# The first attention group of a batch moves into the step before, y is turned ahead of sim, A and u behind K

## The chip, the cores and the metric

The kernel runs on one core of a Trainium2 chip. Its time is the time on the device in microseconds (us), the median of several runs. The engines are TensorE (PE in the rows), VectorE (DVE), ScalarE (ACT), GpSimd (POOL) and SyncE (SP), which issues the DMAs.

## The reference

A decoder block in float32 on `x` of 32 batches × 256 tokens × 512 and a context of the same size, three residual stages:

```python
x = x + attn(layernorm(x))          # 16 heads of 32, causal, q = k = v = the normalised x
x = x + xattn(layernorm(x), ctx)    # e = layernorm(x)
x = x + ffn(layernorm(x))           # y = layernorm(x)

# xattn
Sim  = (e @ w1)[:, :, None] + (ctx @ w2)[:, None, :] + einsum('bid,bjd->bij', e * w3, ctx) + b_sim
A    = softmax(Sim, axis=2);  hq = einsum('bij,bjd->bid', A, ctx)
hc   = einsum('bi,bid->bd', softmax(max(Sim, axis=2)), e)      # one row for a batch
out  = concat([e, hq, e * hq, e * hc]) @ W_qv + b_qv

# ffn, x_prev = x shifted by one token
xr = mu_r * x + (1 - mu_r) * x_prev;  xk = mu_k * x + (1 - mu_k) * x_prev
out = sigmoid(xr @ W_r.T) * (square(relu(xk @ W_k.T)) @ W_v.T)
```

## The kernel before

The five engines' programs are written out by hand, each in its own order, and joined by semaphores. A loop over `i` runs the stages of four batches at once: in step `i`, `pre` works on batch p = i+1 (load and normalise x, transpose it to xT, scores of group 0), `att` on n = i, `xa` (cross attention) on m = i−1 and `ffn` on l = i−2. Steps −1, 0 and 1 and the steps 31, 32 and 33 are written out with the stages that have a batch; steps 2 to 30 are a loop in hardware (29 rounds of the same instructions).

Attention goes by four groups of four heads. `score_passes(n, g)` puts the scores of a group into `ps_scores` (four banks of PSUM), ScalarE takes the exponential into `probs` (`exp_scores`), POOL zeroes what the causal mask hides (`mask`), and TensorE multiplies with the values (`value_blocks`), 24 matmuls of 64 columns into the bank of `pv{g}`; VectorE divides by the sum in `scale_values`. There is one `ps_scores` and one `probs`, so a group's exponential must wait for the value blocks of the group before.

All other products use the remaining four banks of PSUM, T0, T1, D0 and D1. The table `FILLS` lists for each bank which products fill it in a step and in which order; `claim` waits until the fill before was drained, and `fill_number` works out the semaphore's value. `tmp`, two scratch tiles, has such a list in `TMP_USES`. Products of precision take three passes: each operand is split into a rounded high part (`_hi`, ScalarE) and the rest (`_lo`, VectorE or POOL), and TensorE runs high × high, high × low and low × high (`passes`). `turn` is a transpose of eight 128×128 blocks into two banks.

TensorE's order in a loop step was: sim (24 matmuls), yT, value blocks 0, the transposes of A, scores 1, u broadcast over the partitions, K (48), value blocks 1, scores 2, R (24), hq (24), value blocks 2, scores 3, V (24), value blocks 3, the features h from hq (26) and from eh = e·hq (24), eT, merged features of token tile 0 (12), cT, merged features of tile 1 (12), xT, scores 0 of the next batch. Here sim is the scores of cross attention, A its normalised softmax, u the row maximum that gives hc, and the merged features are those of e with the weights `weff` = W1 + hc·W4 that VectorE builds in each step (`merge`, `merged_lo`). Then the loop begins again.

VectorE closes a step with h0 and h1 (`add_features`, `stats_y`), the low parts of cT between them, and the moments of y; it opens the next one with `e_times_w1`, y normalised, the maximum of sim and `mix` of xk. SP's order in a step is the copy of x1 to x1b, the load of x (into `e`'s tile), of the residual x, of the context, and the two stores. The copy waits for h0 and h1, the load of x for `e_times_w1` and eT, and `scale_values` of group 0 waits for the copy.

The weights W_k, W_r and W_v must be transposed once: twelve pieces of four transposes through banks D0 and D1 (`turn_weights`, `turned_hi`, `turned_lo`), those of W_k and W_r in step −1, those of W_v in step 0 ahead of value blocks 0. Their raw rows are loaded in halves into `x1b`, `y`, `x2` and `eTf` (`load_staged`); the last two matrices of the cross attention pass through the same tiles (`staged_hi`, `staged_lo`).

## Time and profile before

| | us |
|---|---|
| median of three runs | 2067.09 (2065.5 to 2068.78) |
| the profiled run | 2069.57 |
| its span, first to last instruction | 2067.5 |
| TensorE busy | 1944.8 |
| VectorE busy | 1359.7 |
| ScalarE busy | 912.2 |
| POOL busy | 649.1 |
| mean granted clock of TensorE, share of full speed | 0.969 |

The profile shows one execution. A row of a timeline gives the start in us from the span's start, the duration, the engine, the line of the kernel, the instruction with its output and inputs and how many were merged into the row; in brackets stands how long the engine was idle before it, and for whom. Starts of matmuls are exact; their ends contain the pipeline. Helpers such as `product` or `copy` show one line for all their uses, so the tiles tell what a row is. The tile `area_c` holds cT and later aT, `area_e` ew and later eh, `area_m` xk, the context's rows and part of `weff`, `area_x` xr and hq, `area_k` the activated k and the rest of `weff`.

### The profile page before, as it was taken

What the parts mean: (1) busy time and instruction counts of PE and PEld (TensorE: products, weight loads), DVE (VectorE), ACT (ScalarE), POOL (GpSimd) and SP (SyncE); (2) the same over time, 40 slices, a digit from 0 to 9 for tenths busy, and PEclk for the clock granted to TensorE, in tenths of its full rate; (3) what the DMA queues carried; (4) which work ended last, traced back from release to release, by engine and by line L of the source; (5) the groups of instructions that cost most, each with busy time, mean ns of one, the idle gap of its engine ahead of it and who ended that gap; (6) DMA issues with size and microseconds to landing.
All of it is one profiled execution on the core that took longest, in us unless ns stands there. A gap on an engine that the chain in (4) does not pass through costs nothing. (4 is left out here: it accounts for less than half of the span.)

```text
span 2067.5 us, 37392 instructions
## 1 busy us (share of the span) xinstructions
PE 1944.8 (94%) x13424; PEld 1727.7 (84%) x13424; DVE 1359.7 (66%) x2867; ACT 912.2 (44%) x1587; POOL 649.1 (31%) x690
## 2 busy tenths in 40 slices
PE   5689999999999999999999999999999999999987
PEld 4678888888888888888888888888888888888876
DVE  2466676676676676676676667666667667667664
ACT  2343445444445444345444345544444544434532
POOL 2223233323333333333332333332323332333321
PEclk7689999999999999999999999999999999999989
DMA  5101011111011111011111011111101111101100
GB/s 193 41 32 37 35 51 41 51 41 47 24 51 41 50 41 51 25 46 46 46 41 51 30 41 51 41 51 41 43 28 51 41 51 41 51 20 51 36 16 21
DMA packets 44084, 92.04 MB, mean 45 GB/s; under 512 B 3488, under 2 KB 3488, under 8 KB 44064
## 3 DMA queue, kind: packets, MB, share of 16 engines
q1 hardware_dynamic: 43744, 91.24, 12.3%
q0 software_dynamic: 320, 0.53, 0.1%
q8 instruction: 13, 0.21, 0.0%
q14 instruction: 7, 0.06, 0.0%
HBM read 58.20 MB, written 16.78 MB: 36 GB/s over the span
## 5 line engine op out<-in xcount | busy, mean ns | idle before, releaser
L344 POOL TENSOR_SCALAR_AFFINE_SELECT probs<-probs 128x512 f32<-128x512 f32 x256 | 175.1, 708 | 592.0 <-ACT probs L431 592.0
L431 ACT ACTIVATE probs<-ps_scores,neg_shift 128x1536 f32<-128x1536 f32 x128 | 197.9, 1546 | 150.7 <-PE ps_scores L905 150.7
L924 PEld LDWEIGHTS T<-xn,probs 128*128 128x128 f32 x1536 | 188.5, 200 | 15.9 <-issue 13.5
L924 PE MATMUL T<-xn,probs 128*128 128x64 f32 x1536 | 188.3, 282 | 12.7 <-POOL probs L344 12.7
L403 ACT ACTIVATE eTf<-T 128x512 f32<-128x512 f32 x64 | 34.9, 595 | 350.0 <-PE T L844 350.0
L924 PE MATMUL D<-xn,probs 128*128 128x64 f32 x1536 | 183.7, 277 | 4.6 <-POOL probs L344 3.1
L924 PEld LDWEIGHTS D<-xn,probs 128*128 128x128 f32 x1536 | 181.7, 196 | 5.2 <-issue 3.4
L852 PE MATMUL D<-wqv_hi,area_x 128*128 128x512 f32 x512 | 169.9, 393 | 0.0
L852 PE MATMUL D<-wqv_hi,area_e 128*128 128x512 f32 x512 | 162.9, 389 | 0.0
L403 ACT ACTIVATE area_k<-tmp 128x512 fp32r<-128x512 f32 x128 | 80.8, 631 | 179.3 <-DVE tmp L668 174.3
L394 POOL TENSOR_TENSOR area_e<-tmp,area_e 128x512 fp32r<-128x512 f32 x64 | 81.2, 1291 | 236.4 <-ACT area_e L403 236.4
L762 DVE TENSOR_TENSOR area_x<-D,area_x 128x512 fp32r<-128x512 f32 x32 | 22.1, 692 | 156.4 <-ACT area_x L403 156.4
L351 POOL TENSOR_TENSOR x<-x,y 128x512 f32<-128x512 f32 x64 | 95.5, 1493 | 89.5 <-DVE y L663 89.5
L668 DVE SCALAR_TENSOR_TENSOR tmp<-wqv,hc 128x512 f32<-128x512 f32 x128 | 122.3, 997 | 0.1
L901 PE MATMUL ps_scores<-xT 32*128 32x256 f32 x1024 | 97.0, 450 | 25.6 <-ACT xT L403 25.2
L812 DVE TENSOR_SCALAR tmp<-eTf,w_col 128x256 f32<-128x256 f32 x64 | 23.6, 413 | 147.2 <-ACT eTf L403 147.2
L852 PEld LDWEIGHTS D<-wqv_hi,area_x 128*128 128x128 f32 x512 | 97.1, 190 | 20.5
L852 PEld LDWEIGHTS D<-wqv_hi,area_e 128*128 128x128 f32 x512 | 96.1, 188 | 19.9
L852 PE MATMUL T<-area_m,wkT_hi 128*128 128x256 f32 x512 | 103.0, 302 | 6.6 <-DVE area_m L605 2.5
L378 POOL TENSOR_TENSOR area_m<-ctx_sb,area_m 128x512 fp32r<-128x512 f32 x64 | 106.2, 1679 | 2.7
L852 PE MATMUL D<-wqv_lo,area_x 128*128 128x512 f32 x256 | 101.1, 395 | 0.0
L852 PE MATMUL T<-area_c,area_e 128*128 128x256 f32 x768 | 100.7, 288 | 0.0
(175 smaller groups left out, 4921.4 us busy)
## 6 DMA issues: line engine op xcount, KB each, us to landing
e<-in_x SPq DMA_DIRECT2D x32, 512.0 KB, 3.4
ctx_sb<-in_ctx SPq DMA_DIRECT2D x32, 512.0 KB, 3.3
x_res<-in_x SPq DMA_DIRECT2D x32, 512.0 KB, 4.3
x1b<-x SPq DMA_DIRECT2D x32, 512.0 KB, 2.9
out<-x SPq DMA_DIRECT2D x64, 256.0 KB, 2.0
wqv<-in_L_xattn_W_qv SPq DMA_DIRECT2D x4, 512.0 KB, 7.8
x1b<-in_L_ffn_W_k SPq DMA_DIRECT2D x1, 512.0 KB, 4.3
y<-in_L_ffn_W_k SPq DMA_DIRECT2D x1, 512.0 KB, 6.7
```

The lines of the kernel that those rows point to most:

```text
L344: last = pool.affine_select(out=diag, in_=diag, compare_op=ALU.is_ge, fill=0.0, base=0, pattern=[[0, R], [1, P]], channel_multiplier=-1)
L351: pool.tensor_tensor(x2[:, t, :], x2[:, t, :], y[:, t, :], ALU.add).then_inc(out_ready, 1)
L378: last = pool.tensor_tensor(c_rows[1][:, t, :], ctx_sb[:, t, :], c_rows[0][:, t, :].bitcast(F32), ALU.subtract)
L394: pool.tensor_tensor(ewT[1][:, 2 * h:2 * h + 2, :], half(tmp[h][:]), ewT[0][:, 2 * h:2 * h + 2, :].bitcast(F32), ALU.subtract)\
L403: return act.activation(dst, src, ACT.Copy)
L431: act.activation(probs[:], ps_scores[:, :, 0:3 * P], ACT.Exp, bias=neg_shift[:], scale=SCALE)\
L668: dve.scalar_tensor_tensor(tmp[c % 2][:], wqv4[:, c, :], hc[:, c:c + 1], wqv1[:, c, :], ALU.mult, ALU.add).then_inc(f_ready["weff"], 1)
L762: dve.tensor_tensor(hqT[1][:, 2 * h:2 * h + 2, :], half(ps[bank][:]), hqT[0][:, 2 * h:2 * h + 2, :].bitcast(F32), ALU.subtract)
L812: last = dve.tensor_scalar(half(tmp[1][:])[:, c % 2, :], eTf[:, c, :], w3_col[:, c:c + 1], w2_col[:, c:c + 1], ALU.mult, ALU.add)
L852: yield pe.matmul(dst, lhs[x], rhs[w], start=start and n == 0, stop=stop and n == 2)
L901: pe.matmul(ps_scores[:, r, 0:S], rows[:, 0:P], rows, start=True, stop=True)
L924: last = pe.matmul(dst[:, at:at + 2 * HD], probs[:, r, cols], head(k, g * R + r), start=k == 0, stop=k == t)
```

## The change

Group 0 of a batch leaves the step of its batch: its exponential, mask and value blocks, and the scores of group 1, are issued at the end of the step before, behind cT. xT moves ahead of the eh features, scores 0 behind eT, and the merged features of both tiles follow one another. yT is turned ahead of sim; the transposes of A stand behind K and value blocks 2, u behind scores 3; value blocks 3 stand ahead of V. TensorE's order in a loop step becomes: yT, sim, value blocks 1, scores 2, K, value blocks 2, A, scores 3, u, R, hq, value blocks 3, V, h from hq, xT, eh features, eT, scores 0, merged features, cT, value blocks 0, scores 1.

The other engines follow. POOL masks groups 1, 2 and 3 and, last, group 0 of the next batch. ScalarE takes the exponential of group 0 behind the high parts of ew, and copies xT before eT. VectorE normalises x and takes the statistics of e before the merges, computes `e_times_w1` as soon as e is there, scales group 0 behind y, and splits cT behind the moments of y. The sums for hc use `tmp` as scratch, no longer y. The fills are dealt out anew over the four banks.

The weights go through banks D1 and T1: the four pieces of W_k in step −1 around scores 0, those of W_r in step 0 ahead of value blocks 1, those of W_v behind scores 2. The rounded b_qv, on which SP's loads in step 0 wait (`b_hi`), is made behind the pieces of W_r. A one-column copy on ScalarE at the very start is new. The numbers of instructions are otherwise the same. Cut to its core, without the rewritten helpers for the weights:

```diff
@@ -48,6 +48,5 @@
-    "T0": [("sim", "xa"), ("aT", "xa"), ("k0", "ffn"), ("r1", "ffn"), ("v0", "ffn"), ("eT0", "att"), ("cT0", "att"),
-           ("xT0", "pre")],
-    "T1": [("yT0", "ffn"), ("pv1", "att"), ("hq1", "xa"), ("pv3", "att"), ("eT1", "att"), ("cT1", "att"),
-           ("xT1", "pre")],
-    "D0": [("yT1", "ffn"), ("r0", "ffn"), ("pv2", "att"), ("h0", "xa")],
-    "D1": [("pv0", "att"), ("ub", "xa"), ("k1", "ffn"), ("hq0", "xa"), ("v1", "ffn"), ("h1", "xa")],
+    "T0": [("sim", "xa"), ("k0", "ffn"), ("aT", "xa"), ("v0", "ffn"), ("xT0", "pre"), ("eT0", "att"), ("cT0", "att")],
+    "T1": [("yT1", "ffn"), ("ub", "xa"), ("hq0", "xa"), ("v1", "ffn"), ("xT1", "pre"), ("eT1", "att"),
+           ("cT1", "att")],
+    "D0": [("pv1", "att"), ("k1", "ffn"), ("r1", "ffn"), ("pv3", "att"), ("h0", "xa"), ("pv0", "pre")],
+    "D1": [("yT0", "ffn"), ("pv2", "att"), ("r0", "ffn"), ("hq1", "xa"), ("h1", "xa")],
@@ -59,3 +58,12 @@
-TMP_USES = [("xk", "ffn", "xk", 2, 2), ("xr", "ffn", "xr", 2, 2), ("ka", "ffn", "ka", 2, 2), ("eh", "xa", "eh", 2, 2),
-            ("weff", "xa", "weff", C, C), ("ew", "att", "ew", 2, 2)]
-SETUP_FILLS = {"D0": 6, "D1": 6}
+TMP_USES = [("xk", "ffn", "xk", 2, 2), ("xr", "ffn", "xr", 2, 2), ("ka", "ffn", "ka", 2, 2), ("hc", "xa", "hc", C, C),
+            ("eh", "xa", "eh", 2, 2), ("weff", "xa", "weff", C, C), ("ew", "att", "ew", 2, 2)]
...
+def setup_fills(bank, i):
+
+    if bank not in TURN_BANKS or (bank == "T1" and isinstance(i, int) and i < 0):
+        return 0
+    return TURNS // len(TURN_BANKS)
...
@@ -358 +371 @@
-                    mask(n, 0)
+                    mask(n, 1)
...
-                    mask(n, 1)
+                    mask(n, 2)
...
-                    mask(n, 2)
+                    mask(n, 3)
@@ -386 +399 @@
-                    mask(n, 3)
+                    root("e", n)
@@ -391 +403,0 @@
-                    root("e", n)
@@ -396,0 +409,2 @@
+                if "pre" in on:
+                    mask(p, 0)
...
@@ -477,9 +488,0 @@
-                if first_step:
-                    act.wait_ge(small_loaded, 7 * 16)
-                    copy(b_pair[:], x1[:, 0, :]).then_inc(b_hi, 1)
-                    copy(per_row[:], x_res[:, 0, 0:P]).then_inc(b_hi, 1)
-                if "att" in on:
-                    exp_scores(n, 0)
-                if first_step:
-                    turned_hi(1)
-                    turned_hi(2)
@@ -490,0 +494,8 @@
+                if "att" in on:
+                    exp_scores(n, 1, "pv0", i - 1)
+                if first_step:
+                    for t in range(C, 2 * C):
+                        turned_hi(t)
+                    act.wait_ge(small_loaded, 7 * 16)
+                    copy(b_pair[:], x1[:, 0, :]).then_inc(b_hi, 1)
...
@@ -494,4 +504,0 @@
-                if "xa" in on:
-                    wait_filled(act, "sim", i)
-                    act.wait_ge(neg_max_ready, m + 1)
-                    sim_exp(0)
@@ -500,0 +508,2 @@
+                if "ffn" in on:
+                    split_hi("xk", xkT, l, i)
@@ -501,0 +511,3 @@
+                    wait_filled(act, "sim", i)
+                    act.wait_ge(neg_max_ready, m + 1)
+                    sim_exp(0)
@@ -502,0 +515,5 @@
+                if "att" in on:
+                    exp_scores(n, 2, "pv1", i)
+                if first_step:
+                    for t in range(2 * C, 3 * C):
+                        turned_hi(t)
...
@@ -512 +534,4 @@
-                    exp_scores(n, 1)
+                    exp_scores(n, 3, "pv2", i)
+                if first_step:
+                    for name in split_whole:
+                        staged_hi(name)
...
@@ -532,3 +547,0 @@
-                if "att" in on:
-                    exp_scores(n, 3)
-                if "xa" in on:
...
+                if "pre" in on:
+                    for h in range(2):
+                        wait_filled(act, f"xT{h}", i)
+                        copy(xT[:, 2 * h:2 * h + 2, :], half(ps[BANK[f"xT{h}"]][:]))\
+                            .then_inc(drained[BANK[f"xT{h}"]], 1)
+                if isinstance(i, int) and i == -1:
+                    turned_hi(0)
+                    turned_hi(1)
@@ -544,0 +563,2 @@
+                    if first_step:
+                        act.wait_ge(w_split, 2)
@@ -562 +581,0 @@
-                    psum_hi("cT", cT, cT_hi, i)
@@ -564,4 +583,4 @@
-                    for h in range(2):
-                        wait_filled(act, f"xT{h}", i)
-                        copy(xT[:, 2 * h:2 * h + 2, :], half(ps[BANK[f"xT{h}"]][:]))\
-                            .then_inc(drained[BANK[f"xT{h}"]], 1)
+                    if "att" in on:
+                        exp_scores(p, 0, "pv3", i)
+                    else:
+                        exp_scores(p, 0, None, None)
@@ -569 +588,4 @@
-                    turned_hi(0)
+                    turned_hi(2)
+                    turned_hi(3)
+                if "att" in on:
+                    psum_hi("cT", cT, cT_hi, i)
...
@@ -647 +667 @@
-                wait_filled(dve, f"pv{g}", n)
+                wait_filled(dve, f"pv{g}", n if g else n - 1)
...
-                if "xa" in on:
-                    dve.wait_ge(normed["e"], TT * (m + 1))
-                    e_times_w1(0)
@@ -700,0 +730,4 @@
+                if "att" in on:
+                    scale_values(n, 0)
+                if "ffn" in on:
+                    mix("xk", l, i)
@@ -702 +734,0 @@
-                    e_times_w1(1)
@@ -707,4 +739 @@
-                    mix("xk", l, i)
-                if first_step:
-                    turned_lo(1)
-                    turned_lo(2)
+                    split_lo("xk", xkT, l)
...
+                if "att" in on:
+                    scale_values(n, 1)
+                if first_step:
+                    for t in range(2 * C, 3 * C):
+                        turned_lo(t)
@@ -723 +757,6 @@
-                    split_lo("xk", xkT, l)
+                    mix("xr", l, i)
+                    split_lo("xr", xrT, l)
+                    for h in range(2):
+                        dve.wait_ge(f_ready["ka"], 2 * l + h + 1)
+                        bank = BANK[f"k{h}"]
+                        dve.tensor_tensor(tmp[h][:], ps[bank][:], tmp[h][:], ALU.mult).then_inc(drained[bank], 1)
@@ -725 +764,3 @@
-                    scale_values(n, 0)
+                    scale_values(n, 2)
+                if "ffn" in on:
+                    split_lo("ka", kaT, l)
...
+                if "pre" in on:
+                    dve.wait_ge(x_loaded, 16 * (p + 1))
+                    layernorm_stats("x", x_in, p)
+                if isinstance(i, int) and i == -1:
+                    normalise("x", lambda t: xn[:, t, 0:D], lambda t: x_in[:, t, :], p)
+                    for t in range(C):
+                        turned_lo(t)
+                if first_step:
+                    for nth, name in enumerate(split_whole):
+                        staged_lo(nth, name)
...
+                    wait_tmp(dve, "hc", i)
@@ -744,14 +792,2 @@
-                        dve.tensor_tensor_reduce(half(y[:, c // 2, :])[:, c % 2, :], eTf[:, c, :], batt, ub_rsum[:], 0.0, ALU.mult, ALU.add,
...
+                        dve.tensor_tensor_reduce(half(tmp[c // 2][:])[:, c % 2, :], eTf[:, c, :], batt, ub_rsum[:],
+                                                 0.0, ALU.mult, ALU.add, hc[:, c:c + 1]).then_inc(hc_ready, 1)
...
-                    scale_values(n, 2)
+                    scale_values(n, 3)
+                    dve.wait_ge(x_res_loaded, 16 * (n + 1))
+                    wait_drained(dve, "pv2", i)
+                    wait_drained(dve, "pv3", i)
+                    for t in range(TT):
+                        last = dve.tensor_tensor(x1[:, t, :], x1[:, t, :], x_res[:, t, :], ALU.add)
+                    last.then_inc(x1_done, 1)
+                if "pre" in on and "att" in on:
+                    wait_filled(dve, "pv3", i)
+                    normalise("x", lambda t: xn[:, t, 0:D], lambda t: x_in[:, t, :], p)
+                if "att" in on:
+                    dve.wait_ge(x1_done, n + 1)
+                    layernorm_stats("e", x1, n)
...
@@ -807,0 +838,3 @@
+                    dve.wait_ge(normed["e"], TT * (n + 1))
+                    e_times_w1(0)
+                    e_times_w1(1)
...
@@ -832,3 +853,0 @@
-                if "att" in on:
-                    psum_lo("cT", cT, cT_hi, 2, n, i)
-                if "xa" in on:
@@ -837,0 +857,2 @@
+                if "att" in on:
+                    psum_lo("cT", cT, cT_hi, 2, n, i)
...
@@ -959,0 +984,3 @@
+                if "ffn" in on:
+                    pe.wait_ge(normed["y"], TT * (l + 1))
+                    turn("yT", lambda t, c: y[:, t, c * P:(c + 1) * P], i)
@@ -970,3 +996,0 @@
-                if "ffn" in on:
-                    pe.wait_ge(normed["y"], TT * (l + 1))
-                    turn("yT", lambda t, c: y[:, t, c * P:(c + 1) * P], i)
@@ -974 +998,2 @@
-                    turn_weights(2)
+                    for t in range(C, 2 * C):
+                        turn_weights(t)
@@ -976,12 +1001,5 @@
-                    value_blocks(n, 0)
...
-                if "att" in on:
-                    score_passes(n, 1)
-                if "xa" in on:
-                    broadcast_u()
+                    value_blocks(n, 1, i)
+                    score_passes(n, 2)
+                if first_step:
+                    for t in range(2 * C, 3 * C):
+                        turn_weights(t)
@@ -1001,2 +1019,12 @@
-                    value_blocks(n, 1)
-                    score_passes(n, 2)
+                    value_blocks(n, 2, i)
...
+                    for j in range(TT):
...
+                if "att" in on:
+                    score_passes(n, 3)
+                if "xa" in on:
+                    broadcast_u()
@@ -1019,2 +1047 @@
-                    value_blocks(n, 2)
-                    score_passes(n, 3)
+                    value_blocks(n, 3, i)
@@ -1025,2 +1051,0 @@
-                if "att" in on:
-                    value_blocks(n, 3)
@@ -1034,0 +1060,7 @@
+                if "pre" in on:
+                    pe.wait_ge(normed["x"], TT * (p + 1))
+                    turn("xT", lambda t, c: xn[:, t, c * P:(c + 1) * P], i)
+                if isinstance(i, int) and i == -1:
+                    turn_weights(0)
+                    turn_weights(1)
+                if "xa" in on:
@@ -1036,2 +1068,2 @@
-                    for t in range(TT):
-                        features(t, ehT, lambda c: parts(wqv3, ALL, c, ALL), False)
+                    feature_half(0)
+                    feature_half(1)
@@ -1040,0 +1073,7 @@
+                if "pre" in on:
+                    wait_drained(pe, "xT0", i)
+                    wait_drained(pe, "xT1", i)
+                    score_passes(p, 0)
+                if isinstance(i, int) and i == -1:
+                    turn_weights(2)
+                    turn_weights(3)
@@ -1044 +1083,2 @@
-                    features(0, eT, lambda c: parts(weff[c], ALL, 0, ALL), True)
+                    merged_features(0)
+                    merged_features(1)
@@ -1048,2 +1087,0 @@
...
-                if "pre" in on:
-                    wait_drained(pe, "xT0", i)
-                    wait_drained(pe, "xT1", i)
-                    score_passes(p, 0)
-                if isinstance(i, int) and i == -1:
-                    turn_weights(1)
+                    value_blocks(p, 0, i)
+                    score_passes(p, 1)
```

## Rows read from the trace of the kernel before

**Rows 1.** The page, busy us, share of the span and count of each engine.

```profile
PE 1944.8 (94%) x13424; PEld 1727.7 (84%) x13424; DVE 1359.7 (66%) x2867; ACT 912.2 (44%) x1587; POOL 649.1 (31%) x690
```

**Rows 2.** Waits of TensorE: waiting tile, releaser, us in total, times, longest.

```profile
PE T L844 <- DVE a L720: 28.3, 31, 2.9
PE ps_scores L901 <- ACT xT L403: 25.2, 31, 0.8
```

**Rows 3.** Timeline of TensorE, one step: start, us, instructions [idle before].

```profile
1000.87 1.03 PE L844 MATMUL T<-ident,xn 128*128 128x128 f32 x8
...
1002.72 0.71 PE L901 MATMUL ps_scores<-xT 32*128 32x256 f32 x8 [0.82 <-ACT xT L403]
...
1003.59 3.13 PE L852 MATMUL T<-area_c,area_e 128*128 128x256 f32 x24
1006.55 0.60 PE L844 MATMUL T<-ident,y 128*128 128x128 f32 x4
...
1007.43 2.79 PE L924 MATMUL D<-xn,probs 128*128 128x64 f32 x24
1011.07 0.65 PE L844 MATMUL T<-ident,a 128*128 128x128 f32 x4 [0.85 <-DVE a L720]
1011.65 0.71 PE L901 MATMUL ps_scores<-xT 32*128 32x256 f32 x8
...
1012.86 0.68 PE L946 MATMUL D<-ident,u 128*128 128x128 f32 x4 [0.27 <-DVE x L651]
1013.69 0.50 PE L852 MATMUL T<-area_m,wkT_hi 128*128 128x256 f32 x2
```

**Rows 4.** Timeline of TensorE, later in that step.

```profile
1019.54 2.79 PE L924 MATMUL T<-xn,probs 128*128 128x64 f32 x24
1022.26 0.71 PE L901 MATMUL ps_scores<-xT 32*128 32x256 f32 x8
...
1054.85 1.03 PE L844 MATMUL T<-ident,e 128*128 128x128 f32 x8
```

**Rows 5.** Timeline of TensorE, a longer step.

```profile
886.34 1.11 PE L844 MATMUL T<-ident,a 128*128 128x128 f32 x4 [0.85 <-DVE a L720]
...
941.50 0.71 PE L901 MATMUL ps_scores<-xT 32*128 32x256 f32 x8 [0.82 <-ACT xT L403]
```

**Rows 6.** Timeline of VectorE, end of the step of rows 4.

```profile
1060.00 1.27 DVE L598 TENSOR_TENSOR area_c<-T,area_c 128x512 fp32r<-128x512 f32 x2
1062.29 0.69 DVE L819 TENSOR_TENSOR x<-D,x1b 128x512 f32<-128x512 f32 x1 [1.02 <-PE D L852]
...
1064.15 0.17 DVE L620 TENSOR_SCALAR var_y<-moments_y 128x2 f32<-128x2 f32 x1
...
1065.36 1.00 DVE L625 TENSOR_SCALAR y<-x,moments_y,rstd_y 128x512 f32<-128x512 f32 x2
```

**Rows 7.** Timeline of ScalarE, then of POOL, the same stretch.

```profile
1057.58 1.15 ACT L403 ACTIVATE area_e<-tmp 128x512 fp32r<-128x512 f32 x2
...
1058.29 2.54 POOL L394 TENSOR_TENSOR area_e<-tmp,area_e 128x512 fp32r<-128x512 f32 x2 [7.30 <-ACT area_e L403]
...
1066.75 1.35 POOL L344 TENSOR_SCALAR_AFFINE_SELECT probs<-probs 128x512 f32<-128x512 f32 x2 [1.66 <-ACT probs L431]
```

**Rows 8.** Timeline of TensorE in steps 0 and 1.

```profile
60.71 5.35 PE L924 MATMUL T<-xn,probs 128*128 128x64 f32 x24 [3.15 <-POOL probs L344]
...
117.65 0.77 PE L1033 MATMUL D<-b_pair,per_row 128*128 128x512 f32 x1
```

**Rows 9.** The page, DMA issues: KB each, median us to landing.

```profile
x1b<-x SPq DMA_DIRECT2D x32, 512.0 KB, 2.9
```

**Rows 10.** Timeline of VectorE, from the low parts of eh to e.

```profile
1033.70 1.47 DVE L605 TENSOR_TENSOR area_e<-tmp,area_e 128x512 fp32r<-128x512 f32 x2
...
1051.10 1.00 DVE L625 TENSOR_SCALAR e<-x,moments_e,rstd_e 128x512 f32<-128x512 f32 x2 [0.90 <-POOL rstd_e L336]
```

**Rows 11.** Timeline of VectorE in step 32.

```profile
1985.90 2.80 DVE L625 TENSOR_SCALAR y<-x,moments_y,rstd_y 128x512 f32<-128x512 f32 x2 [0.65 <-POOL rstd_y L336]
```

250 lines of the change are left out of this document (107 added, 143 removed).

## The prediction

> **What bounds the kernel now.** I read the busy times first. TensorE works 94% of the span, VectorE 66% [rows 1], so only what makes TensorE wait, or leaves it at the lower clock, can give time back. In the list of waits two pairs recur in nearly every step: TensorE waits for VectorE's normalised `a` before the transposes of A, and for ScalarE's copy of xT before the scores of group 0 [rows 2]. The timeline of one loop step shows what each costs [rows 3]. The step repeats every 61.22 us (1002.72 to the same scores at 1063.94). I compare starts, not busy times, because a matmul's own duration contains pipeline latency:
> - xT to scores 0: 1000.87 to 1002.72 is 1.85 us. Eight transposes cost 0.88 without a wait (yT, 1006.55 to 1007.43), at best 0.80 for the longer rows. Lost: about 1.05.
> - value blocks 0 to the transposes of A: 1007.43 to 1011.07 is 3.64; the same blocks of group 1 take 2.72 (1019.54 to 1022.26) [rows 4]. Lost: 0.92.
> - A's four transposes take 0.58 to the next start against 0.44 (half of yT): 0.14. The scores behind them take 1.21 until u starts, against 0.87 (1002.72 to 1003.59): 0.34. u takes 0.83 until K, against 0.44: 0.39.
>
> So a step loses 2.84 us, and holds 61.22 − 2.84 = 58.38 us of pure TensorE work. The change neither adds nor removes a matmul, so 58.38 is the floor of a step.
>
> **Clock.** Some steps are longer. Scores 0 at 941.50 follow the A transposes at 886.34 by 55.16 us, where plain steps have 1063.94 − 1011.07 = 52.87; in that step the transposes last 1.11 instead of 0.65, the length at the lower level (1.2 instead of 2.4 GHz) [rows 5, 3]. I found six such steps among 29: two 2.3 us and four 0.8 to 0.9 us longer, 8.0 us together, each beginning at or just behind the 0.85 us wait for `a`, never behind the 0.82 us wait for xT.
>
> **Part by part, in a loop step.**
> 1. Waits removed. Between xT and scores 0 now lie the eh features (24 matmuls, over 5 us) and eT: they hide ScalarE's 1.1 us copy. A's transposes stand behind K and value blocks 2, some 8 us more cover for `a`. 1.05 + 0.92 go.
> 2. The short pieces. A, scores 3, u and R still follow one another closely, each with waits and register sums. Their losses of 0.14, 0.34 and 0.39 come right behind a stall, when TensorE's queue is empty. Between 0 and all 0.87 remains; I take 0.3, since the waits behind them (x1 drained, `a`) are gone and only issue remains.
> 3. The new wait. y is now turned first. Behind the last merged feature lie cT (0.80), value blocks 0 (2.72) and scores 1 (0.87): cover of 4.39. VectorE takes h1 at 1062.29, 0.20 after TensorE went on to xT (1062.09, one step after 1000.87), and finishes var_y at 1064.32 [rows 6]. Then the two low parts of cT (1.27), moved behind the moments, stand ahead of y, and 0 to 0.4 us for the head of the loop (an estimate: in the old kernel y starts 1.04 us after var_y, at 1065.36, with one VectorE instruction, a half of e·w1, between; 1.04 less its 0.7). y takes 1.00. With this, y is normalised at 1066.6 to 1067.0, plus 0.1 to TensorE; the cover ends at 1062.09 + 4.39 = 1066.48. The new wait is 0.2 to 0.6; I take 0.5. Queued behind it are yT, sim and everything else on TensorE; ScalarE waits for yT with `prev`.
> 4. Value blocks 0 need mask 0. eT starts at 1054.85 [rows 4]. ScalarE ends the high parts of ew at 1058.73, then exponentiates; POOL ends the low parts at 1060.83, then masks in 1.35 [rows 7], so until 1062.2. TensorE gets there after eT, scores 0, 24 merged features and cT: 1054.85 + 7.24 (to 1062.09, with its eT and cT) + 0.87 = 1062.96. Free, with 0.75 in hand. Were that cover gone, each us would cost 30.
> 5. Exp 1 and mask 1 cost 3.15 from the end of scores to the value blocks (the gap at 60.71 [rows 8]); yT and sim cover 3.84. Free. D0 must be drained by `scale_values(0)`, 0.66 behind y: free.
> 6. K needs xk split. From yT: exp 1 first on ScalarE (to about 1.3 us), four `prev` and VectorE's mixes until 4.1, the maximum of sim (filled at 3.8) until 4.9, low parts until 5.5 and 6.2. K comes at 7.4 (0.87 + 2.96 + 2.72 + 0.87). Free by over 1 us.
> 7. SP. The x input no longer waits for e·w1 in the new step, so x1b, x and x_res are issued back to back. x1b lands 2.9 us after issue [rows 9], at about 1065.9; `scale_values(0)` wants it at 1067. The others queue behind it. Free; the price if not is in the rivals.
> 8. VectorE before eT. V now follows value blocks 3, so `gate` and the merges shift. In the old trace e is ready 52.10 − 35.17 = 16.9 us (1035.17 to 1052.10) after the low parts of eh, waits included [rows 10]; the work itself is 14. In the new order eh is split 6.5 us behind the first hq matmul, so e is ready at 20.5. TensorE reaches eT after hq, value blocks 3, V, h, xT and eh features: 2.87 + 2.72 + 5.6 + 6.0 + 0.8 + 5.45 = 23.4. Free by about 3 us.
>
> POOL only permutes masks; e·w1 (1.6 us) is done before the step ends, in VectorE's idle time.
>
> **Sum of the loop.** The xT loss goes 29 times (1.05 × 29 = 30.5), the others 30 times (1.79 × 30 = 53.7); the new wait and the remnant come 30 times (0.8 × 30 = 24.0): 60.2 us. Of the 8.0 us of low clock I take half, 4: its place of origin goes, but a new wait stands behind the same kind of light matmuls. Bounds of the loop: 2.64 × 30 + 8 = 87 at best; at worst, wait 0.7 and remnant 0.87, (2.84 − 1.57) × 30 = 38 with the clock as now.
>
> **Start.** Weights of wv are turned before value blocks 0 in the old kernel; now the groups begin at once and weights fill the gaps of 3.15 us. I walked it with durations at the low clock (value blocks 5.35, scores 1.9, four weight pieces 4.5): value blocks 3 begin near 55 instead of 60.71 [rows 8]. The load of wv waits for `b_hi`, which now stands behind the second matrix, and value blocks 1 for VectorE's queue with the same; both are in this number. Batch 1's group 0 and scores 1 are then done inside step 0, step 1 has no K to hide mask 2 (3.15 again), and h starts near 110 instead of 117.65. By the end of the prologue that is 10 us; between 3 and 16.
>
> **End.** Without a next batch, yT in step 32 has only cT for cover and waits some 4 us, as sim and y together waited before; A and u come behind K: 0.5 us lost.
>
> Total: 60.2 + 4 + 10 − 0.5 = 73.7 us. The profiled span is 2067.5, its run 2069.57, the median 2067.09, so the sum gives a span of 1993.8 and a time of about 1993.
>
> **A rule of the pages, weighed.** In step 32 of the old trace the two halves of y take 2.80 us instead of 1.00, while POOL subtracts eT's low parts [rows 11]. The Trainium skill, page "SBUF — State Buffer", section "Who interferes with whom", says that such a VectorE instruction and a GpSimd one exclude each other for a whole instruction. The row agrees. It speaks against putting y on the critical path. In the loop POOL's next work, mask 1, needs scores 1, which end with the cover, so nothing overlaps y.
>
> **Rivals.**
> - A: y meets POOL all the same, because mask or root slip. Each y then costs 1.8 us more (2.80 − 1.00), 30 × 1.8 = 54: time 2047. For: the row of step 32. Against: POOL's order and the 1.5 us of exp ahead of mask 1.
> - B: the low clock. The new wait comes behind value blocks and scores; if it drops the clock each step, at 0.8 to 2.3 us, 24 to 69 us go, and the 4 counted: 2021 to 2066. For: the six steps. Against: a wait of 0.5 is shorter than 0.82, which never did.
> - C, slower: VectorE, not TensorE, arrives last at eT. If gates, merges (0.7 to 1.2 us each beside POOL) and the ScalarE exchanges make e later than reckoned by over 3 us, TensorE waits; from 3 + 2.5 us on (the whole gain of (60 + 14) / 30 a step) the kernel is slower. At 6.5 us late, 30 × 3.5 = 105 − 74: 2098. For: 44 us of VectorE work in 61 and a nearly unbroken queue from hq to eT. Against: 3 us in hand.
> - D: the three loads delay x1b, each adding 2.9: scale 0, mix and K slip by up to 2 us: 2050.
> - E: nothing of it shows, because waits move only (2067).
>
> **Chances.** Forecast 0.70 (own range 1976 to 2012), A 0.04, B 0.09, C 0.08, D 0.05, E 0.04. The range for 8 in 10 reaches into B: 1974 to 2030. This kernel's measurement tells 0.2% (4 us) from no change. Faster: 0.70 + 0.04 + 0.09 + 0.05 and a little of E, 0.88; same 0.04; slower 0.08.
>
> **What would show it.** Step period near 59.2 (61.22 less 2.04); no wait of TensorE for `a` or xT in the loop; a new one for y of 0.2 to 0.6 behind scores 1; none for probs, e or area_m in the loop; fewer steps at the low clock; value blocks 3 of batch 0 near 55; h of step 1 near 110. Wrong if TensorE waits over 1 us for y, or at all for e, weff or the gates.

## The result and the profile after

The changed kernel takes 1967.28 us (median of four runs, 1961.18 to 1970.58) against 2067.31 for the kernel before beside it: a ratio of 0.951 [0.948, 0.954]. That is faster, by 26 us more than I forecast (1993), and below my range (1974 to 2030). The profiled run took 1964.01 with a span of 1962.3.

The page of the changed kernel, busy times, and under it the DMA issues (KB each, median us to landing); then TensorE's waits (us in total, times, longest):

```profile
span 1962.3 us, 37391 instructions
PE 1910.6 (97%) x13424; PEld 1708.7 (87%) x13424; DVE 1357.0 (69%) x2867; ACT 925.1 (47%) x1588; POOL 617.8 (31%) x690
...
x1b<-x SPq DMA_DIRECT2D x32, 512.0 KB, 3.3
```

```profile
PE D L942 <- POOL probs L357: 11.7, 4, 3.5
PE T L865 <- DVE xn L645: 11.6, 2, 8.5
PE D L865 <- DVE y L645: 9.0, 2, 4.9
```

Both waits of [rows 2] are gone. Those left occur at most four times in the run, at its two ends; none recurs in the loop. TensorE works 97% of the span where it worked 94% [rows 1]. The new wait for y that I had forecast did not come. The timeline of TensorE over one loop step answers [rows 3] and [rows 4] (start, duration, instructions):

```profile
1004.28 1.03 PE L865 MATMUL T<-ident,ctx_sb 128*128 128x128 f32 x8
1005.16 2.79 PE L942 MATMUL D<-xn,probs 128*128 128x64 f32 x24
1007.88 0.71 PE L919 MATMUL ps_scores<-xT 32*128 32x256 f32 x8
...
1008.75 0.65 PE L865 MATMUL D<-ident,y 128*128 128x128 f32 x4
...
1024.62 0.61 PE L865 MATMUL T<-ident,a 128*128 128x128 f32 x4
1025.15 0.71 PE L919 MATMUL ps_scores<-xT 32*128 32x256 f32 x8
...
1026.02 0.71 PE L964 MATMUL T<-ident,u 128*128 128x128 f32 x4
1026.48 0.48 PE L873 MATMUL D<-wrT_hi,area_x 128*128 128x512 f32 x1
...
1067.22 0.65 PE L865 MATMUL D<-ident,y 128*128 128x128 f32 x4
```

From yT to the same yT is 1067.22 − 1008.75 = **58.47 us**, and all 29 rounds of the loop agree within 0.02. The floor that I had worked out was 58.38. No bracket stands behind yT: TensorE has no idle time before it. VectorE's timeline of that stretch answers [rows 6]:

```profile
1004.48 0.69 DVE L707 TENSOR_TENSOR x<-D,x1b 128x512 f32<-128x512 f32 x1 [1.30 <-PE D L873]
...
1006.34 0.17 DVE L640 TENSOR_SCALAR var_y<-moments_y 128x2 f32<-128x2 f32 x1
1006.42 1.28 DVE L618 TENSOR_TENSOR area_c<-T,area_c 128x512 fp32r<-128x512 f32 x2
1007.62 1.00 DVE L645 TENSOR_SCALAR y<-x,moments_y,rstd_y 128x512 f32<-128x512 f32 x2
```

var_y ends 2.23 us after TensorE went on to cT (1006.51 − 1004.28), just as I had read it from the old trace. But the low parts of cT start 0.08 after var_y starts, and y starts 1.20 after they do. Nothing is left of the 0 to 0.4 us that I had added for the head of the loop. y ends at 1008.62, 0.13 before TensorE takes it. That is no slack: where TensorE does wait for y it also takes it 0.13 to 0.14 after its end (experiment 4), so y is just in time, to about 0.01 us. In the old trace the idle time that I had read as the head of the loop ends in nothing that the profile shows (`issue`):

```profile
1003.46 0.75 DVE L679 CUSTOM_DVE_ANT_0 a<-e,w_row,b_sim_col 128x512 f32<-128x512 f32 x1 [0.36 <-issue]
```

In the new order the head of the loop lies behind the low parts of cT, which keep VectorE busy for 1.28 us. That this hides it is my reading; no run tests it.

**Where the 105.2 us of span (2067.5 − 1962.3) come from.** These are the two profiled runs; the medians differ by 100.0. The removed waits give 29 × 1.05 + 30 × 1.79 = 84.2, less 30 × 0.09 that remain (58.47 − 58.38): 81.5. The low clock in the loop, 8.0 us before, is gone: no step is longer. By the start of yT in step 2 the kernel is 12.9 us ahead: it starts at 131.68, and the same amount of work would be done at 144.5 in the old order (scores 0 start at 140.08, and they, value blocks 0 and scores 1 take 4.46). From the end of the merged features of step 31 to the end of the span, 82.9 us remain where 85.2 did: 2.3. Together 104.7; 0.5 is not attributed.

### The profile page after: what moved, and what is told of

Its sections match the earlier page's. It is cut to its first block, busy times and chain, and to the rows that moved or that the text cites. A ratio compares the mean times of both kernels' runs of the same rounds, so it can differ in the third digit from the quotient of the medians.

```text
span 1962.3 us, 37391 instructions
## 1 busy us (share of the span) xinstructions
PE 1910.6 (97%) x13424; PEld 1708.7 (87%) x13424; DVE 1357.0 (69%) x2867; ACT 925.1 (47%) x1588; POOL 617.8 (31%) x690
## 4 chain that ended last, share of the span: by engine, by line
PE 96%; DVE 1%; POOL 1%; ACT 1%; issue 0%; POOLq 0%; DVEq 0%; ACTq 0%
PE D L873 43%; PE T L873 21%; PE D L942 18%; PE T L865 6%; PE ps_scores L919 4%; PE ps_scores L923 1%; PE D L865 1%; PE T L964 1%; PE D L1058 1%; ACT probs L443 0%; POOL probs L357 0%; DVE y L645 0%; DVE wrT_lo L601 0%; DVE xn L645 0%; POOL area_e L406 0%
## 5 line engine op out<-in xcount | busy, mean ns | idle before, releaser
L942 PE MATMUL D<-xn,probs 128*128 128x64 f32 x3072 | 370.3, 279 | 15.2 <-POOL probs L357 11.7
L942 PEld LDWEIGHTS D<-xn,probs 128*128 128x128 f32 x3072 | 366.5, 198 | 16.7 <-issue 12.5
L417 ACT ACTIVATE area_m<-tmp 128x512 fp32r<-128x512 f32 x128 | 80.9, 632 | 206.6 <-DVE tmp L688 191.2
L406 POOL TENSOR_TENSOR area_e<-tmp,area_e 128x512 fp32r<-128x512 f32 x64 | 81.5, 1297 | 293.7 <-ACT area_e L417 293.7
L873 PE MATMUL T<-wvT_hi,area_k 128*128 128x512 f32 x512 | 166.5, 396 | 0.0
L873 PE MATMUL D<-wrT_hi,area_x 128*128 128x512 f32 x512 | 166.0, 395 | 0.0
L349 POOL TENSOR_TENSOR rstd_e<-var_e,neg_half 128x2 f32<-128x2 f32 x32 | 35.9, 1123 | 394.4 <-DVE var_e L640 394.4
L707 DVE TENSOR_TENSOR x<-D,x1b 128x512 f32<-128x512 f32 x64 | 44.3, 692 | 122.1 <-PE D L873 122.1
L873 PEld LDWEIGHTS T<-wvT_hi,area_k 128*128 128x128 f32 x512 | 96.2, 188 | 19.5
L873 PEld LDWEIGHTS D<-wrT_hi,area_x 128*128 128x128 f32 x512 | 96.2, 188 | 19.2
L417 ACT ACTIVATE area_c<-T 128x512 fp32r<-128x512 f32 x96 | 53.8, 595 | 125.2 <-PE T L865 125.2
```

Of the source, the lines that this page charges most:

```text
L349: pool.tensor_tensor(rstd[n][:], var[n][:], neg_half[:], ALU.pow).then_inc(rstd_done[n], 1)
L406: pool.tensor_tensor(ewT[1][:, 2 * h:2 * h + 2, :], half(tmp[h][:]), ewT[0][:, 2 * h:2 * h + 2, :].bitcast(F32), ALU.subtract)\
L417: return act.activation(dst, src, ACT.Copy)
L707: dve.tensor_tensor(x2[:, t, :], ps[BANK[f"h{t}"]][:], x1b[:, t, :], ALU.add)\
L873: yield pe.matmul(dst, lhs[x], rhs[w], start=start and n == 0, stop=stop and n == 2)
L942: last = pe.matmul(dst[:, at:at + 2 * HD], probs[:, r, cols], head(k, g * R + r), start=k == 0, stop=k == t)
```

## The experiments

Each edit is made in the changed kernel, unless it says "the kernel before". Ratios are to the kernel before on the same chip.

### 1. The kernel before, with A behind scores 1

```diff
@@ TensorE, kernel before
-                    (the transposes of A)
                 if "att" in on:
                     score_passes(n, 1)
+                    (the transposes of A)
```

> The kernel before with one edit on TensorE alone: scores 1 go ahead of the transposes of A. Sum-of-losses theory (the one of my prediction, each wait worth its own length): the 0.85 us wait for a goes, the step falls from 61.22 to about 60.2, the low-clock steps vanish with it, time 30 to 38 us shorter (2030 to 2037). Rival (the wait is handed on): u, the next product, is put into the bank of value blocks 0, which VectorE drains only at 1012.71 behind the low parts of xk; A and scores 1 together are done at 1011.6, so u waits 1.2 us instead of 0.27 and starts at the same 1012.86. Step 61.2, time the same within 5 us, a wait of about 1.2 us for VectorE's x before u, and low-clock steps remain.

Measured: 2059.77 us, ratio 0.997 [0.995, 0.998]. Timeline of TensorE, and its waits:

```profile
1005.54 0.68 PE L946 MATMUL D<-ident,u 128*128 128x128 f32 x4 [1.14 <-DVE x L651]
```

```profile
PE D L946 <- DVE x L651: 34.1, 30, 1.1
```

The wait for `a` is gone from the list, but it is only handed on: u, next in line, waits 1.14 us for its bank, which VectorE drains in `scale_values` (the x of the row). The normal step is 61.21, as before. The gain of 7.6 us matches the 8.0 of low clock: all steps are alike, where six were longer [rows 5]. So cover for `a` alone brings nothing but that; u has to move as well.

### 2. The kernel before, with xT ahead of the last merged features

```diff
@@ TensorE, kernel before
+                    turn("xT", ...)
                     features(1, eT, ..., True)
-                    turn("xT", ...)
```

> The kernel before with one edit on TensorE alone: xT is turned ahead of the last twelve merged features, so ScalarE's copy is hidden and scores 0 need no wait. Sum-of-losses theory: 1.05 us a step go, 30 us in all, time about 2036, step 60.2. Rival (handed on): yT stood 5.68 us behind the last feature and y is ready 4.3 to 4.4 us behind it; with xT and the wait gone from there the cover is 3.83, so a new wait of 0.5 us for y appears; the maximum of sim comes later against yT by 0.5 us and makes the wait for a longer by as much. Step 60.7 to 61.2, time 0 to 15 us shorter.

Measured: 2168.71 us, ratio 1.049 [1.048, 1.051]: slower. The step takes 64.85 us. Timeline of TensorE (idle before in brackets):

```profile
1041.83 1.16 PE L844 MATMUL T<-ident,xn 128*128 128x128 f32 x8 [1.32 <-DVE area_c L598]
...
1050.61 0.65 PE L844 MATMUL T<-ident,y 128*128 128x128 f32 x4 [0.94 <-DVE y L625]
...
1056.01 0.65 PE L844 MATMUL T<-ident,a 128*128 128x128 f32 x4 [1.68 <-DVE a L720]
```

The wait for xT's copy (0.82) is gone. Two new ones stand in its place, and the wait for `a` has grown from 0.85 to 1.68. xT uses the banks that cT filled just before, so it waits until VectorE has split cT. Neither expectation had this. Behind it y and `a` come late, because TensorE reaches them sooner and VectorE does not. The waits add 2.3 of the 3.64 us by which the step is longer. The clock goes with them: behind the wait for `a` it falls in every step (0.51 from 1057.30 to 1060.70), and u lasts 1.19 instead of 0.68.

```profile
1057.80 1.19 PE L946 MATMUL D<-ident,u 128*128 128x128 f32 x4 [0.21 <-DVE x L651]
```

The new order of the fills, and the place of `y` and `a` on VectorE, are what the change needs to move xT at all.

### 3. yT behind sim again

```diff
@@ TensorE
-                    turn("yT", ...)
                     (sim)
+                    turn("yT", ...)
```

> The changed kernel with one part undone: TensorE runs sim first and turns y behind it, in every step; nothing else is altered. In the changed kernel the step is 58.47 us and yT starts 0.13 us after y is normalised, without a wait. Theory (cover): with 2.96 us more cover y has 3 us in hand, but prev, mix and the low parts of xk start about 1.9 us later (prev is held by the exponential of group 1 until then, not by yT), end at about 1017.0 where K now starts at 1016.13 and they end at 1015.5; since K takes its halves one by one TensorE waits 0.2 to 0.9 us before K, the step is 58.6 to 59.3, the time 0 to 25 us longer, less some 3 us won in step 32, where sim hides part of the wait for y (4.95 us). Rival (order of y carries part of the gain in full): K waits over 1.5 us each step, the time grows by 45 us or more. Second rival (nothing hangs on it): step 58.47, time the same or 3 us shorter.

Measured: 1986.55 us, ratio 0.961 [0.959, 0.963]. TensorE's waits, its timeline, then ScalarE's and VectorE's:

```profile
PE T L873 <- DVE area_m L625: 19.7, 30, 2.5
```

```profile
1026.11 0.50 PE L873 MATMUL T<-area_m,wkT_hi 128*128 128x256 f32 x2 [0.59 <-DVE area_m L625]
...
1025.76 0.20 ACT L485 ACTIVATION_READ_ACCUMULATOR a<-T,neg_max 128x1 f32 x1
...
1024.76 1.28 DVE L625 TENSOR_TENSOR area_m<-tmp,area_m 128x512 fp32r<-128x512 f32 x2
```

With sim first, y has three more us of cover, but K waits 0.59 us, and the step is 59.16. The profile puts the wait down to the low parts of xk, as I had expected. It is another: K's first matmul asks for the first half of xk alone, and that half ends at 1025.44 (0.68 after 1024.76). K also fills bank T0, which holds sim until ScalarE's second exponential has read it, and that ends at 1025.96. In all 29 steps K starts 0.15 behind the end of that instruction, as u in [rows 3] starts 0.15 behind VectorE (1012.86, 1012.71). So the order of y counts through a longer chain: yT first starts ScalarE's `prev`, VectorE's mixes and, behind them, the maximum of sim and the exponentials earlier. It is worth 19 us of the 100.

### 4. y made later, by one and by two instructions

```diff
@@ allocations
+        late = sb("late", [P, 2, 6])      # 48 bytes a partition, ahead of eTf
@@ VectorE, between the moments of y and cT
+                    for k in range(1):        # 2 in the second version
+                        dve.bn_stats(late[:, k, :], x2[:, k, :])
                     psum_lo("cT", cT, cT_hi, 2, n, i)
```

> The changed kernel with one superfluous VectorE instruction (statistics of one token tile of x2 into a scratch tile, 0.69 us in the rows of stats_y) between the moments of y and the low parts of cT, so y is normalised 0.6 to 0.7 us later. Theory: y is ready only about 0.1 us before TensorE wants it, so TensorE now waits 0.5 to 0.6 us for y in each of 30 steps; step 59.0 to 59.1, time 15 to 19 us longer. If the low clock comes with such a wait behind value blocks and scores, some steps are 0.8 to 2.3 us longer on top. Rival (slack that the rows do not show, 0.7 us or more): no wait, step 58.47.

> The changed kernel with two extra bn_stats of 0.69 us each, into a scratch tile, between the moments of y and the low parts of cT, so y comes 1.38 us later in each of 31 steps. Theory (the wait alone): with one extra statistics y was waited for 0.53 us, so here 1.22, and the step is 59.47 + 0.69 = 60.2 us; 29 x 0.69 = 20 us over the version with one, a time near 2017. Rival (low clock, my rival B): a wait of this length behind the light matmuls of the scores brings the clock down, as the wait of 0.85 for a behind value blocks 0 did six times in the kernel before; then some steps are 0.8 to 2.3 us longer and the granted clock falls below 0.97; if all were, 2040 to 2084.

Measured: 1996.30 us, ratio 0.966 [0.964, 0.968], with one; 2019.12, ratio 0.976 [0.973, 0.979], with two. y and yT in the timelines of VectorE and TensorE, with one:

```profile
1025.72 0.99 DVE L646 TENSOR_SCALAR y<-x,moments_y,rstd_y 128x512 f32<-128x512 f32 x2
...
1026.85 0.65 PE L868 MATMUL D<-ident,y 128*128 128x128 f32 x4 [0.53 <-DVE y L646]
```

and with two, over two steps of the loop, followed by the two stretches' busy times (us; TensorE, its loads, VectorE, ScalarE, POOL; granted clock):

```profile
675.24 1.07 PE L868 MATMUL D<-ident,y 128*128 128x128 f32 x4 [1.12 <-DVE y L646]
...
736.88 0.65 PE L868 MATMUL D<-ident,y 128*128 128x128 f32 x4 [1.12 <-DVE y L646]
```

```profile
615.18:675.24 60.06, 58.94 (x418) 52.28 (x419) 42.58 (x91) 28.63 (x50) 19.14 (x21) 1.00 0.12 41
675.24:736.88 61.64, 60.52 (x419) 53.86 (x419) 42.65 (x91) 28.75 (x50) 19.15 (x21) 0.97 0.13 45
```

The step is 59.47 with one and 60.06 with two. The second instruction adds 0.59 of wait and 0.59 of step, so y has no slack: each 0.1 us that it comes later costs 3 us. The first added 1.00 to the step, 0.60 of it as time at yT; the other 0.40 was open, and experiment 6 settles it. The low clock appears in 2 of the 29 steps with a wait of 1.12 (1.58 us each), in none with 0.53. In the row at 675.24 the transposes last 1.07 instead of 0.65: behind the wait the clock is at its lower level (1.2 GHz), and the granted clock of that step is 0.97.

### 5. POOL at work beside y

```diff
@@ allocations
+        beside = sb("beside", [P, D], mybir.dt.bfloat16)      # 1024 bytes a partition, ahead of eTf
@@ POOL, ahead of its first step
+            pool.wait_ge(small_loaded, 7 * 16)
@@ POOL
                     root("y", l)
+                    pool.tensor_tensor(beside[:], w1_row[:], w1_row[:], ALU.add)
```

> The changed kernel with one extra addition of a 128x512 row on POOL into a scratch tile, right behind the root of y in each step, so that it runs while VectorE normalises y; nothing waits for its result. This is my rival A made to happen. If a POOL instruction and the two halves of y exclude each other (as y took 2.80 instead of 1.00 in step 32): POOL adds from 1007.3 to about 1008.6, y's halves end at 1008.6 to 1009.6 instead of 1008.62, TensorE waits 0.4 to 1.0 us for y in each step and 12 to 35 us are lost (1980 to 2002). If they share the port without loss: no wait and a time of 1967.

Measured: 1983.69 us, ratio 0.959 [0.956, 0.962]. Timeline of POOL, VectorE and TensorE:

```profile
1021.24 1.04 POOL L374 TENSOR_TENSOR beside<-w_row 128x512 bf16<-128x512 f32 x1
1021.60 1.42 DVE L650 TENSOR_SCALAR y<-x,moments_y,rstd_y 128x512 f32<-128x512 f32 x2
...
1023.16 0.65 PE L870 MATMUL D<-ident,y 128*128 128x128 f32 x4 [0.36 <-DVE y L650]
```

y takes 1.42 instead of 1.00, TensorE waits 0.36 for it, and the step is 58.90: 0.43 longer, 29 × 0.43 = 12.5 us in the loop. The rest of what this run lost has another cause: the added wait for small loads holds POOL up at the very start, and the first matmul starts at 14.81 instead of 8.45, and yT of step 2 at 139.64 instead of 131.68, 8.0 us later. Only the loop counts for y. The mechanism of rival A is real; its place was not taken, since POOL has nothing to do there. The wait is at the low edge of what was expected (0.4 to 1.0), because the addition is shorter than reckoned (1.04, not 1.3) and one half of y, not both, met it. The Trainium skill, page "SBUF — State Buffer", section "Who interferes with whom", calls it an exclusive lock. The rows agree as far as they go: the first half of y, which meets the addition, lasts 0.97 instead of 0.54, the second, behind it, 0.53; the end of POOL's row is too rough to say more.

The changed kernel has the same meeting in every step, at an instruction that has time: the low parts of xk, while POOL subtracts eT's low parts.

```profile
1013.53 1.99 DVE L625 TENSOR_TENSOR area_m<-tmp,area_m 128x512 fp32r<-128x512 f32 x2
...
1011.86 2.51 POOL L376 TENSOR_TENSOR eT_lo<-eTf,eT_hi 128x512 fp32r<-128x512 f32 x2
```

The first half of xk lasts 1.39 here and 0.68 in experiment 3, where POOL has ended before. K still starts 1.2 behind the end of that half.

### 6. The place of the tiles

```diff
@@ allocations
+        late = sb("late", [P, 2, 6])      # 48 bytes, unused; 64 bytes, used, in the second version
         eTf = sb("eTf", [P, C, S])
```

> The changed kernel with nothing added but an unused scratch tile of 48 bytes a partition ahead of eTf, which moves eTf and all tiles behind it (among them the operands of the matmuls) by 48 bytes. Open from the version with one extra statistics: its step grew by 1.00 us, of which the wait explains 0.60, and its matmuls of 512 columns took 395 to 401 ns where they take 389 to 397. Theory (the place of the tiles): the same durations here, a step of 58.47 + 0.4 = 58.87 us and a time 12 us over the changed kernel's 1967, near 1979. Rival (the wait does it): no difference, 58.47 and 1967.

> The version with one extra bn_stats ahead of the low parts of cT, but with its scratch tile padded to 64 bytes a partition, so that the tiles behind it move by 64 instead of 48. Theory (the place of the tiles): the matmuls keep the durations of the changed kernel, the step is 58.47 + 0.60 = 59.07 and the time 1967 + 31 x 0.6 = 1986. Rival (the wait slows the matmuls behind it): 59.47 and 1996, as with 48 bytes.

Measured: 1977.16 us, ratio 0.957 [0.955, 0.958], for the unused tile; 1994.78, ratio 0.964 [0.963, 0.966], for the late y with 64 bytes. The groups of matmuls by line and form (busy us, mean ns of one | idle), changed kernel first, then the version with the unused tile:

```profile
L873 PE MATMUL D<-wrT_hi,area_x 128*128 128x512 f32 x512 | 166.0, 395 | 0.0
L873 PE MATMUL D<-area_m,wkT_hi 128*128 128x256 f32 x512 | 93.5, 283 | 0.0
```

```profile
L874 PE MATMUL D<-wrT_hi,area_x 128*128 128x512 f32 x512 | 168.6, 400 | 0.0
L874 PE MATMUL D<-area_m,wkT_hi 128*128 128x256 f32 x512 | 91.8, 279 | 0.0
```

No instruction is added, no wait appears, and the step is 58.87: the 0.40 us of experiment 4. The matmuls of 512 columns in R, V and the features h lose 3 to 6 ns each, those of K with 256 win 4; the merged features change by −2 to 3. With 64 bytes the durations and the step (59.47) are those of 48 bytes, so the second theory's 59.07 is refuted: that the tiles move by no multiple of 64 is not the reason. The 1024 bytes of the scratch tile in experiment 5 left these durations as they were. Which distance counts, and which of the moved tiles, was not tried.

### 7. A and u ahead of K again

```diff
@@ TensorE
                     value_blocks(n, 1, i)
+                    (the transposes of A)
                     score_passes(n, 2)
+                    broadcast_u()
                     (K, value blocks 2, scores 3; without A and u)
```

The fill order of bank T0, ScalarE's copy of A and VectorE's low part of it are moved to match.

> The changed kernel with A and u put back ahead of K (A behind value blocks 1, u behind scores 2; fill order of bank T0, ScalarE's copy and VectorE's low part of A moved to match). Theory (what counts is who drains and delivers, not the wait seen before): a is ready 1.0 us after value blocks 1 end, so A waits 1.0 to 1.2 us; u fills T1, which now holds yT1 until the mix of xr, behind the exponential of group 2 and four prev: it waits about 4 us. Step 63 to 64 instead of 58.47, time 135 to 165 us longer than the changed kernel, slower than the kernel before. Rival (each wait worth what it was before, 0.92 + 0.14 + 0.34 + 0.39): step 60.3, 54 us longer than the changed kernel.

Measured: 2207.22 us, ratio 1.068 [1.066, 1.070]: slower than the kernel before. TensorE's waits, and its timeline:

```profile
PE T L964 <- DVE tmp L655: 128.2, 31, 4.2
PE T L865 <- DVE a L749: 34.3, 31, 2.8
```

```profile
1002.50 0.65 PE L865 MATMUL T<-ident,a 128*128 128x128 f32 x4 [1.05 <-DVE a L749]
...
1008.18 1.22 PE L964 MATMUL T<-ident,u 128*128 128x128 f32 x4 [4.17 <-DVE tmp L655]
```

u fills the bank that holds half of yT, and that half is free only when VectorE has mixed xr from it. VectorE's row (`tmp`, L655) ends it:

```profile
1007.26 0.86 DVE L655 SCALAR_TENSOR_TENSOR tmp<-T,mu_r_col,prev 128x256 f32<-128x256 f32 x2
```

With the banks dealt out as they are, K must stand between. I had costed A and u behind K as cover for `a` alone; the cover for this bank is the larger part. After the 4.17 us wait the clock is down in every step: from 1008.18 to 1014.29 the granted clock is 0.50, and 1.00 behind it. A step takes 66.33 in the mean ((2005.02 − 147.66) / 28, from u to u): 7.86 more, of which the two waits are 5.22; the remaining 2.6 go with the low clock. I had expected the waits only, hence a total too small.

### 8. The start: the pieces of W_v ahead of value blocks 1

```diff
@@ TensorE, step 0 (ScalarE's high and VectorE's low parts of W_v are moved alike)
-                    for t in range(C, 2 * C):      # W_r
+                    for t in range(C, 3 * C):      # W_r and W_v
                         turn_weights(t)
```

> The changed kernel with one part undone: the four pieces of W_v are turned right behind those of W_r, ahead of value blocks 1 of batch 0, instead of between scores 2 and value blocks 2 (TensorE, ScalarE and VectorE alike). Theory (the gap of 3.15 us behind scores is free room, and the load of W_v is not there yet): W_v is loaded behind b_hi (26.2) and lands near 35, so value blocks 1 start near 39.5 instead of 27.81, value blocks 2 and 3 follow by 10.1 each instead of 12.4 and 10.1; value blocks 3 start near 59.7 instead of 50.31, the time is 9 us longer (7 to 12), nothing changes from step 1 on. Rival (the prologue is bound by loads or by VectorE, not by TensorE's order): value blocks 3 within 2 us of 50.3, time the same.

Measured: 1977.79 us, ratio 0.957 [0.955, 0.958]. TensorE's timeline in step 0, changed kernel first:

```profile
27.81 5.38 PE L942 MATMUL D<-xn,probs 128*128 128x64 f32 x24 [2.98 <-DVE x L671]
...
40.20 5.38 PE L942 MATMUL D<-xn,probs 128*128 128x64 f32 x24 [0.56 <-DVE wvT_lo L601]
...
50.31 5.35 PE L942 MATMUL D<-xn,probs 128*128 128x64 f32 x24 [3.14 <-POOL probs L357]
```

```profile
37.10 0.66 PE L863 MATMUL D<-ident,x1b 128*128 128x128 f32 x2 [8.71 <-DMA y<-in_L_ffn_W_v]
...
63.75 5.35 PE L940 MATMUL D<-xn,probs 128*128 128x64 f32 x24 [3.14 <-POOL probs L357]
```

Value blocks 3 stand at 63.75 instead of 50.31, and the time is 10.5 us longer: within what was expected, but the main part is a wait of 8.71 for the DMA of W_v, since the pieces now come before their rows. Weights between the groups fill waits for exp and mask, and give the load time to arrive.

### 9. An earlier b_qv, and sim first in step 32

The wait of 2.98 in the row at 27.81 is for `scale_values(0)`, which stands on VectorE behind the rounded b_qv and the low parts of W_r.

```diff
@@ ScalarE, VectorE, step 0
+                    (b_qv rounded and split, scale_values(0))
                     (high, low parts of W_r)
-                    (b_qv rounded and split, scale_values(0))
@@ TensorE, step 32, second version only
-                    turn("yT", ...)
                     (sim)
+                    turn("yT", ...)
```

> The changed kernel with the rounded b_qv made at the head of step 0 again (ScalarE ahead of the exponential of group 1, VectorE's part and scale_values(0) ahead of the low parts of W_r). In the changed kernel value blocks 1 of batch 0 wait 2.98 us for scale_values(0) and start at 27.81, and W_v is loaded from 26.6 on. Theory: the wait goes, value blocks 1 start near 24.9, all that follows is 3 us earlier (2 to 5), W_v is there in time; time 2 to 5 us shorter. Rival (mask 1 or the weight pieces are late next, or the clock takes it back): 0 to 1 us.

> e8_b_early, and in step 32 alone TensorE runs sim ahead of yT, where no value blocks cover the wait for y (4.95 us in the changed kernel). Theory: sim fills that wait; K then waits for xk (5 us behind yT instead of 7.5), so 2 to 3 us more than e8_b_early are won: 4 to 8 us shorter than the changed kernel. Rival: K of step 32 starts at the same time, no gain over e8_b_early.

Measured: 1967.22 us (1961.95 to 1969.50), ratio 0.952 [0.951, 0.954], and 1961.52 (1960.74 to 1969.34), ratio 0.951 [0.949, 0.952]. TensorE's timeline of the first version:

```profile
24.65 2.86 PE L945 MATMUL D<-xn,probs 128*128 128x64 f32 x24 [0.30 <-PE T L868]
33.32 5.38 PE L945 MATMUL D<-xn,probs 128*128 128x64 f32 x24 [0.82 <-DVE wvT_lo L602]
43.44 5.36 PE L945 MATMUL D<-xn,probs 128*128 128x64 f32 x24 [3.14 <-POOL probs L357]
```

Value blocks 3 are 6.9 us earlier (43.44 against 50.31); by yT of step 2 4.3 are left (127.38 against 131.68), and in the profiled span 2.1 (1960.2). The medians are the same. The missing 2.2 are lost at the end, with the same waits: from cT of step 31 on this run takes 85.0 us at a granted clock of 0.87, the changed kernel 82.9 at 0.91. The second version trades the waits of step 32 for y (4.95) and of K (1.90) for one of 2.6 for the low parts of cT ahead of sim and one of 3.9 for ScalarE's `a` ahead of K: 0.6 us of span. Neither interval lies apart from that of the changed kernel (0.948 to 0.954), so neither is shown to be faster.

## Why the prediction was wrong, point by point

The direction was right, and so was the mechanism of the gain: two waits of every step go, and the start is shorter. The sum was 73.7 us where 100 (medians) to 105 (profiled spans) came. The step that failed is the new wait for y: I had it at 0.5 us in each step, and it is 0. The other terms were mis-sized to the same side; 15 for y, 6 for the remnant, 4 for the clock, 3 for the start and 3 for the end make the 31 us between 73.7 and 104.7.

- **Waits removed (1.05 and 0.92): right.** Both rows are gone. Experiments 1 and 2 add what I had not seen: moved alone, each wait is handed to the next instruction that needs VectorE.
- **New wait for y, taken at 0.5 (0.2 to 0.6): wrong, and the largest term.** It is 0; 30 × 0.5 = 15 us. The cover is 4.47 (1004.28 to 1008.75), not 4.39, since cT takes 0.88 and not 0.80. VectorE's chain from the same point to the end of y is 4.34, not 4.5 to 4.9. The larger part of the error, 0.3 of the 0.5, is the head of the loop, at which I added 0 to 0.4: I took an idle gap of the old trace for a fixed cost. But without it my terms still leave a wait of 0.2 (2.23 + 1.27 + 1.00 + 0.1 − 4.39). That part went because cT is 0.08 longer, and because I added up durations of VectorE that overlap: the low parts of cT start 0.09 before var_y ends, and y 0.08 before they end. That y is neither waited for nor early is chance, not a thing that I had seen: experiment 4 shows that from here on each 0.1 us counts.
- **Remnant of the short pieces, taken at 0.3: too large.** Scores 3 take 0.87 (1025.15 to 1026.02) and u 0.46, close to the floor's 0.44; A takes 0.53 instead of 0.44. The step as a whole is 0.09 above the floor, in which longer transposes of e and the context and shorter groups elsewhere nearly cancel; that is 6 us less than I took.
- **Clock, half of 8.0 counted: all of it went, 4 us.** The length of a wait alone does not tell: in experiment 1, with 1.14 behind scores 1 instead of 0.85 behind value blocks 0, no step was long, and with 1.12 in the changed kernel two were (experiment 4). Rival B asked for a drop at a wait of 0.2 to 0.6: with 0.53 there was none.
- **Start, taken at 10 (3 to 16): 12.9.** I had value blocks 3 of batch 0 near 55 and h of step 1 near 110; they stand at 50.31 and 105.80. I had walked all of it at the low clock, but the first value blocks take 3.17 and not 5.35, so the clock was high for a part of them. The sum is within the bounds.
- **End, taken at −0.5: +2.3.** y in step 32 waits 4.95 and K behind it 1.90; before, y, `a` and K waited 3.37, 2.89 and 0.64 there. All waits of the end sum to 13.4 us, before to 14.2; the other 1.5 us come with a granted clock of 0.91 instead of 0.88 over the stretch, which I had not counted. In the one other order tried (experiment 9) the wait for y was exchanged for others, not removed.
- **Parts 4 to 8 (mask 0, mask 1, xk, the loads, e): right.** None of them shows as a wait in the loop. What part 6 left out, harmless here, is that K also needs sim's bank (experiment 3). x1b lands 3.3 after issue instead of 2.9, without effect. Value blocks 0 start 1.12 after mask 0 ends at 1004.04 (0.75 reckoned).
- **Rival C and D** did not occur; **A** needs work on POOL behind the root of y (experiment 5).
- **The range.** My own bounds at best, 87 for the loop and 16 for the start less 0.5 at the end, give 2067 − 102.5 = 1964.5. The range stopped at 1974, because I took both gains at the favourable end for unlikely. The loop alone gave 89.5 (81.5 + 8.0), more than my 87, since its best case still held a wait of 0.2. I read the wait, the remnant and the clock as hanging together: if y is in time, nothing stalls, and all three are small at once. The runs fit this but do not prove it. Then their bounds belong in the range as a sum.

## What to carry to other kernels

A gap between two instructions of a queue need not be their cost: ask whether the second one could have been queued already. Take a chain on one engine from start to start, as rows overlap. Where two chains meet at a margin of some tenths of a us, give the case of no wait a chance of its own, and let what depends on it (remnants, clock) go with it. Moving one instruction for cover can hand its wait to the next user of the same engine or bank; look up who drains each bank before and behind the new place. Where an instruction waits for several things, check the named one against the others (experiment 3).

## What the runs showed of the hardware that was not expected

- The place of the tiles in SBUF changes the duration of matmuls: 48 or 64 bytes more ahead of them cost 0.40 us a step (R's of 512 columns: 395 to 400 ns; K's of 256: 283 to 279), 1024 bytes cost nothing. An experiment that adds a scratch tile should be checked for it.
- The clock falls by the place of a wait as well as its length: six low stretches in 29 steps for 0.85 us behind value blocks, every step for 1.68 there (experiment 2), none for 1.14 behind scores in the same kernel, two for 1.12 behind scores in the changed one, every step for 4.17. The rows show it; what sets it is open.
- The times of the changed kernel's runs go with the mean granted clock: 1961.18 at 0.981, 1970.58 and 1970.56 at 0.975. The first version of experiment 9 shows the same: 1961.95 at 0.979, 1969.50 at 0.974. It is no rule for reading times: two runs of the kernel before took 2067.35 at 0.986 and 2067.18 at 0.969. Why the clock differs from run to run was not tested.
